# Sample rows transposed by DMA inside SBUF in place of TensorE

## The diff under test

The 8 transposes and the two copies of each sample go. SyncE issues two DMA transposes for each sample instead, each of 128 rows by 512 float16 columns, from `v` to `xt`, both in SBUF. They wait for the high and low parts of the sample, and for the scores that last read this half of `xt`; the scores wait for them. SyncE issues them in slot c for sample c + 2, ahead of that slot's loads and stores that wait for the attention sum. The columns of `v` are reordered so that the four blocks of 128 lie side by side, `xt` becomes 288 columns wide, and the high parts wait for the transposes that read the same buffer of `v` four samples earlier. The order of all other work in the slots is kept.

```diff
-ONE, HI, HALF, HI2, LO2, LO1, VW = 1, 2, 194, 258, 322, 386, 514
+ONE, HI, HALF, LO2, HI2, LO1, VW = 1, 2, 194, 258, 322, 386, 514
+XW = 288
-        xt = sb("xt", [128, 2, 4, S + 1], F16, actx)
+        xt = sb("xt", [128, 2, 4, XW], F16, actx)
@@ SyncE
+            def turn(n):
+                b = n % 2
+                if not valid(n, NB):
+                    return
+                eng.wait_ge(vhi_ready, 3 * (n + 1))
+                eng.wait_ge(vlo_ready, 2 * (n + 1))
+                if after(n, 2):
+                    eng.wait_ge(qk_done, n - 1)
+                for a in range(2):
+                    eng.dma_start_transpose(xt[:, b, :, 128 * a:128 * a + 128],
+                                            v[:, n % 4, a, HI:VW]).then_inc(xt_there[b], 16)
...
+                turn(c + 2)
                 if valid(i, NB):
                     eng.wait_ge(attn_added, 2 * (i + 1))
@@ TensorE
-            def turn(c):
-                n, b = c, c % 4
...
-                eng.wait_ge(vhi_ready, 3 * (n + 1))
-                eng.wait_ge(vlo_ready, 2 * (n + 1))
...
-                for a in range(2):
-                    for k, src in enumerate(split_columns(v[:, b, a, :])):
-                        mm = eng.transpose(ps_t[a][:, k, :], src, ident[:, :])
-                mm.then_inc(t_done, 1)
             def scores(c):
-                eng.wait_ge(xt_ready, 2 * (n + 1))
+                eng.wait_ge(xt_there[b], 32 * (n // 2 + 1))
@@ slot of TensorE
-                turn(c + 1)
@@ ScalarE
-                eng.copy(xt[:, b, :, 128:256], ps_t[1][:, :, :]).then_inc(xt_ready, 1)
             def high_parts(c):
                     if after(n, 4):
                         eng.wait_ge(oc_done, n - 3)
+                        eng.wait_ge(xt_there[n % 2], 32 * (n // 2 - 1))
@@ VectorE
-                eng.tensor_copy(xt[:, b, :, 0:128], ps_t[0][:, :, :]).then_inc(xt_ready, 1)
```

More of the change, by code:

```diff
@@ L194, in build @@
         ps_a, ps_b, ps_left = bank[0], [bank[1], bank[7]], bank[5]
-        ps_t = [bank[b][:, :].bitcast(F16)[:, 0:512].rearrange("p (k n) -> p k n", k=4) for b in (2, 6)]
         ps_tc = [bank[b][:, :].bitcast(F16)[:, 0:512].rearrange("p (k n) -> p k n", k=4) for b in (6, 2, 3, 4, 5)]
@@ L263, in build @@
         vlo_ready = sem("vlo_ready")
-        t_done = sem("t_done")
-        xt_ready = sem("xt_ready")
+        xt_there = [sem(f"xt_there{b}") for b in range(2)]
         xtc_ready = sem("xtc_ready")
@@ L481, in _ @@
             for _ in range(WARM_UP):
-                warm = eng.transpose(ps_t[0][:, 0, :], ident[:, :], ident[:, :])
+                warm = eng.transpose(ps_tc[0][:, 0, :], ident[:, :], ident[:, :])
             warm.then_inc(warmed, 1)
@@ L529, in spread_peaks @@
                 eng.matmul(ps_peak[:, 128:131], ones[:, :], diag[:, :], start=True, stop=True).then_inc(w_peaks, 1)
-            def turn(c):
-                n, b = c, c % 4
-                if not valid(n, NB):
-                    return
-                eng.wait_ge(vhi_ready, 3 * (n + 1))
-                eng.wait_ge(vlo_ready, 2 * (n + 1))
[L538 to L541, removed]
-                for a in range(2):
-                    for k, src in enumerate(split_columns(v[:, b, a, :])):
-                        mm = eng.transpose(ps_t[a][:, k, :], src, ident[:, :])
-                mm.then_inc(t_done, 1)
             def split_columns(r):
-                return r[:, HI:HI + 128], r[:, LO1:VW], r[:, HALF:LO2], r[:, HI2:LO1]
+                return r[:, HI:HI + 128], r[:, HI + 128:LO2], r[:, LO2:LO1], r[:, LO1:VW]
             def product(out, X, t0, t1, s0, s1):
                 eng.matmul(out, X[:, 0, t0:t1], X[:, 0, s0:s1], start=True, stop=False)
[L554 to L557, removed]
+                eng.matmul(out, X[:, 0, t0:t1], X[:, 3, s0:s1], start=False, stop=False)
+                eng.matmul(out, X[:, 3, t0:t1], X[:, 0, s0:s1], start=False, stop=False)
+                eng.matmul(out, X[:, 1, t0:t1], X[:, 2, s0:s1], start=False, stop=False)
+                eng.matmul(out, X[:, 2, t0:t1], X[:, 1, s0:s1], start=False, stop=False)
             def weighted(out, hi, lo, row, first, last):
@@ L563, in weighted @@
                     eng.matmul(out, lo, row[:, ONE:HALF], start=False, stop=False)
-                eng.matmul(out[:, 129:D + 1], hi, row[:, LO2:LO1], start=False, stop=False)
+                eng.matmul(out[:, 129:D + 1], hi, row[:, LO2:HI2], start=False, stop=False)
                 return eng.matmul(out[:, 1:129], hi, row[:, LO1:VW], start=False, stop=last)
@@ L574, in scores @@
                     eng.wait_ge(masks_ready, 8)
+                    eng.wait_ge(c_kept, NC)
                 if after(n, 1):
@@ L684, in fc1_products @@
                     eng.wait_ge(w_low, 2)
-                    eng.wait_ge(xt_ready, 2 * NB)
                 X = xt2[:, b]
@@ L801, in _ @@
             eng.copy(vcp[:, :, HI:HALF], xc32[:, :, :]).then_inc(c_hi, 1)
[L802 to L811, removed]
-                eng.copy(xt[:, b, :, 128:256], ps_t[1][:, :, :]).then_inc(xt_ready, 1)
+            eng.activation(vcp[:, :, HALF:LO2], xc32[:, :, 128:D], ACT.Copy, scale=0.5).then_inc(c_hi, 1)
+            eng.copy(vcp[:, :, HI2:LO1], xc32[:, :, 128:D]).then_inc(c_hi, 1)
             def exponents(c):
@@ L848, in high_parts @@
                         eng.wait_ge(oc_done, n - 3)
+                        eng.wait_ge(xt_there[n % 2], 32 * (n // 2 - 1))
                     eng.copy(v[:, b, :, HI:HALF], x32[:, c % 2, :, :]).then_inc(vhi_ready, 1)
-                    eng.activation(v[:, b, :, HALF:HI2], x32[:, c % 2, :, 128:D], ACT.Copy,
+                    eng.activation(v[:, b, :, HALF:LO2], x32[:, c % 2, :, 128:D], ACT.Copy,
                                    scale=0.5).then_inc(vhi_ready, 1)
-                    eng.copy(v[:, b, :, HI2:LO2], x32[:, c % 2, :, 128:D]).then_inc(vhi_ready, 1)
+                    eng.copy(v[:, b, :, HI2:LO1], x32[:, c % 2, :, 128:D]).then_inc(vhi_ready, 1)
             mid_slot = {LN_SLOT: lambda: scale_weights(0), LN_SLOT + 1: lambda: high_weights(0),
@@ L859, in slot @@
             def slot(c):
-                keep_columns_b(c + 1)
                 if c in mid_slot:
@@ L1015, in low_parts @@
                                   ALU.subtract).then_inc(vlo_ready, 1)
-                eng.tensor_tensor(v[:, b, :, LO2:LO1], x32[:, c % 2, :, 128:D], v[:, b, :, HI + 128:HALF],
+                eng.tensor_tensor(v[:, b, :, LO2:HI2], x32[:, c % 2, :, 128:D], v[:, b, :, HI + 128:HALF],
                                   ALU.subtract).then_inc(vlo_ready, 1)
@@ L1122, in split_rows_c @@
                 low, cols, high = ((slice(LO1, VW), slice(0, 128), slice(HI, HI + 128)),
-                                   (slice(LO2, LO1), slice(128, D), slice(HI + 128, HALF)))[part]
+                                   (slice(LO2, HI2), slice(128, D), slice(HI + 128, HALF)))[part]
                 eng.wait_ge(c_hi, 1)
@@ L1227, in slot @@
                 statistics_there(c + 2)
-                keep_columns(c + 1)
                 aggregate(c + 2, 0)
@@ L1263, in first_slots @@
                     keep_c()
-                    keep_columns(0)
                     normalise(n)
```

## The program it belongs to

```python
h = _L0_tok_ref(x, W, b)                       # patches (196 per sample, K = 768) to D = 192
h = jnp.concatenate([h, txt], axis=1)          # 32 samples, S = 273 rows of 192
h = h + _L0_attn_ref(_layernorm(h))            # below
h = h + _L0_ffn_ref(_layernorm(h), ...)        # 192 -> 768 -> 192, class rows routed apart

def _L0_attn_ref(x):
    scores = jnp.einsum('bsd,btd->bst', x, x) / jnp.sqrt(jnp.float32(D))
    scores = jnp.where(causal[None, :, :], scores, NEG)
    attn = jax.nn.softmax(scores, axis=-1)
    return jnp.einsum('bst,btd->bsd', attn, x)
```

## Baseline

| | before |
|---|---|
| time, median of 3 | 492.64 us |
| profiled execution, its own time | 488.95 us |
| its span | 487.1 us |
| PE busy | 448.8 us (92%) |
| PE weight loads | 373.7 us (77%) |
| DVE busy | 323.7 us (66%) |
| ACT busy | 263.7 us (54%) |
| POOL busy | 176.7 us (36%) |
| DMA | 39.31 MB, mean 81 GB/s |
| PE busy, 120 to 140 us | 19.05 of 20 us |
| DVE, ACT, POOL busy, 120 to 140 us | 13.16, 9.50, 6.35 us |

### Profiler output for the unedited kernel

How to read it: one execution, slowest core, us unless ns; L and a number is a source line. 1 busy time by engine, 2 the same in 40 slices (tenths; PEclk the granted TensorE clock), 3 DMA queues, 4 the chain that set the end, 5 groups by cost and what they waited for, 6 DMA issues and landing times.

```text
span 487.1 us, 10974 instructions
## 1 busy us (share of the span) xinstructions
PE 448.8 (92%) x4154; PEld 373.7 (77%) x4154; DVE 323.7 (66%) x928; ACT 263.7 (54%) x523; POOL 176.7 (36%) x283
## 2 busy tenths in 40 slices
PE   7598999999999988977989999999999999998995
PEld 7488888888898877864657968867977777776775
DVE  0767666666665678876779855763667777788552
ACT  1244444444444466447865674674377766645670
POOL 2423333333333236677153513322333334435100
PEclk9999999999999999999999989999999999999998
DMA  7653333433333322000398100000000000000001
GB/s 251 227 188 90 110 114 109 114 118 106 111 111 101 107 84 72 9 11 6 87 241 299 70 1 32 34 2 34 34 2 34 34 33 34 34 34 34 32 28 54
DMA packets 16931, 39.31 MB, mean 81 GB/s; under 512 B 2781, under 2 KB 7393, under 8 KB 16559
## 3 DMA queue, kind: packets, MB, share of 16 engines
q1 hardware_dynamic: 16879, 38.62, 25.3%
HBM read 30.66 MB, written 7.94 MB: 79 GB/s over the span
## 4 chain that ended last, share of the span: by engine, by line
PE 52%; issue 2%; ACT 0%; DVE 0%; ACTq 0%; DVEq 0%
PE bank L720 7%; PE bank L722 7%; PE bank L721 7%; PE bank L695 5%; PE bank L696 5%; PE bank L697 5%; PE bank L699 5%; PE bank L698 5%; PE bank L671 2%; PE bank L774 2%; PE bank L757 1%; PE bank L755 1%; PE bank L561 0%; DVE x L1197 0%; PE bank L544 0%
## 5 line engine op out<-in xcount | busy, mean ns | idle before, releaser
L1364 DVE SCALAR_TENSOR_TENSOR glo<-g,up,ghi 128x512 f16<-128x512 f32 (+2 forms) x108 | 83.3, 779 | 53.8 <-ACT ghi L900 53.7
L891 ACT ACTIVATE g<-bank,b_sb,down 128x512 f32<-128x512 f32 (+2 forms) x108 | 80.9, 752 | 60.5 <-PE bank L699 53.5
L720 PE MATMUL bank<-w2hi,ghi 128*128 128x192 f16 (+2 forms) x414 | 101.9, 246 | 0.0
L721 PE MATMUL bank<-w2lo,ghi 128*128 128x192 f16 (+2 forms) x414 | 101.8, 246 | 0.0
L722 PE MATMUL bank<-w2hi,glo 128*128 128x192 f16 (+2 forms) x414 | 101.8, 246 | 0.0
L900 ACT ACTIVATE ghi<-g,up 128x512 f16<-128x512 f32 (+2 forms) x108 | 75.1, 698 | 0.0
L488 PE MATMUL bank<-wtok_sb,xa_sb 128*128 128x192 f32 x384 | 69.4, 331 | 2.0 <-DVE hs L1153 2.0
L849 ACT CAST v<-x 128x384 f16<-128x384 f32 x32 | 16.4, 512 | 89.2 <-DVE x L1197 89.2
L488 PEld LDWEIGHTS bank<-wtok_sb,xa_sb 128*128 128x128 f32 x384 | 61.7, 190 | 2.3 <-issue 2.3
L1039 POOL TENSOR_TENSOR v<-x,v 128x512 f16<-128x512 f32 (+2 forms) x18 | 20.5, 1136 | 84.8 <-ACT v L883 84.8
L561 PE MATMUL bank<-v,pp 128*128 128x193 f16 x160 | 37.1, 247 | 8.3 <-issue 6.5
(11 more groups left out here) (196 smaller groups left out, 1045.1 us busy)
## 6 DMA issues: line engine op xcount, KB each, us to landing
xa_sb<-in_xa SPq DMA_DIRECT2D x32, 384.0 KB, 3.2
xb_sb<-in_xb SPq DMA_DIRECT2D x16, 384.0 KB, 3.1
out_ab<-h SPq DMA_DIRECT2D x16, 384.0 KB
ain_sb<-in_ain SPq DMA_DIRECT2D x2, 1440.0 KB, 12.6
aout_sb<-in_aout SPq DMA_DIRECT2D x1, 2880.0 KB, 20.7
hs<-in_txtb SPq DMA_DIRECT2D x32, 45.0 KB
attn_c<-ac SPq DMA_DIRECT2D x32, 25.6 KB
w1st<-in_fc SPq DMA_DIRECT2D x1, 768.0 KB, 5.9
```

The source lines that it names most:

```text
L720: eng.matmul(out, hi, w2hi[:, q, :], start=(q == 0), stop=False)
L721: eng.matmul(out, hi, w2lo[:, q, :], start=False, stop=False)
L891: eng.activation(g32[:, q % 3, 0:N], ps_f1[q % 3][:, 0:N], ACT.Gelu, bias=b1_sb[:, q:q + 1], scale=down[:, 0:1]).then_inc(gelu_done, 1)
L1364: eng.scalar_tensor_tensor(glo[:, c % 2, q, 0:N], g32[:, q % 3, 0:N], up[:, 3:4], ghi[:, c % 2, q, 0:N], ALU.mult, ALU.subtract).then_inc( ...
```

## On the chip

Slower: a run takes 1.9% more time than it did.

The changed kernel took 503.76 us (median of 4 runs, 499.34 to 509.25) against 493.21 us for the kernel before beside it: ratio 1.0189, 95% interval 1.0099 to 1.0278, so it is slower, by about 10 us.

What follows compares the result with a forecast made beforehand. It took a nearly full TensorE and a ring of small steps, 6.16 us a slot, to bind the 32 slots. About 0.3 us less in some 28 slots gives 8 us, so 485 us, range 474 to 515.

Steps and rivals of the forecast that it cites:

- What bounds the slots: In the 32 slots, TensorE nearly full and a ring of small steps bind at once, at 6.16 us a slot.
- the ring alone: VectorE, GpSimd and ScalarE steps between the exponents' last passes: without the 0.42 us copy, about 5.75 us a slot.
- The transposes' length in quiet: From low parts to landed transposes, ahead of the scores: estimated 3 to 5 us a pair, likeliest 4.
- slack: In the new DMA ring over two slots, up to 3.8 us of transposes are free; at 4.6 us the gain is gone.
- 0.3 us less in each of some 28 slots: With transposes of likeliest 4 us, a slot takes about 5.85 us; some 28 slots give 8 us.
- The way to the other side: Pair takes 6 us by slow SyncE issue or patch loads; slot 6.85 us, end near 514 us; slower by over 1%: 0.38.

## Looking back

### Why the prediction was wrong

The prediction had 485 us and a gain; the measured time, 503.76 us, is a loss of 10 us. It lies inside the stated range of 474 to 515 us, which was wide enough for either sign.

**What bounds the slots: right.** A ring of VectorE, GpSimd and ScalarE steps, which closes once a slot, held a slot at 6.16 us, and VectorE's copy of the transposed rows, 0.42 us, was to come out of it. Without the copy a slot in which nothing comes between takes 5.83 to 5.91 us. With one of the two transposes left out such slots take 5.68 and 5.82 us in turn, on the average the 5.75 us that the prediction had for the ring alone.

**The transposes' length in quiet: right, in part by luck.** The forecast was 3 to 5 us, likeliest 4, for the pair of DMA transposes of a sample, of which 3.8 us were slack on the way from the low parts of the rows to the scores. Measured from the low parts to the scores (the lag), it is 3.8 to 3.9 us: 1.25 us until SyncE can issue the second transpose, and 2.5 us from that issue to its landing. The estimate started from a plain transfer of 72 KB that landed in 1.8 us, and no trace of the kernel before had a transpose by DMA, so that it came so near is in part luck.

**The step that failed: 0.3 us less in each of some 28 slots.** The prediction took the likeliest length of one pair for that of all pairs. The lag in quiet uses up the whole slack, so that everything that comes between lengthens the slot. In 17 of the 32 pairs a transpose took over 3.0 us to land, not 2.5, and a slot of samples 2 to 19 took 6.53 us, where 5.87 was to be had and 6.16 was the time before. The main cause of the measured outcome is this lag without room on the path to the scores: TensorE waited 33.2 us for the transposed rows, where it had waited 0.7 us. With only the first of the two DMA transposes issued, a lag of 2.58 us and all other traffic kept, the kernel took 486.96 us, 0.9915 of before, and a slot of samples 2 to 19 took 5.82 us with the patch and instruction loads still there. That run also halves the bytes and SyncE's issue time, so it shows that the length is the cause, not which half of it.

**The way to the other side was named, its cause only in part.** The prediction had a lag of 6 us on every slot, by slow issue or behind patch loads, and 514 us. A pair was late behind patch loads (5.25 us with two issued 1 us ahead), but with all patch loads of the slots left out the changed kernel still took 500.92 us. What remained were instruction loads, which the prediction does not have: one packet that took 1.46 us on a DMA engine made a transpose land 4.2 us after its issue, not 2.5. This is read from the trace without patch loads, in which each of the six late pairs behind the first sample has such a load while its second transpose moves, and the six loads at other times delayed none. In the changed kernel the six longest periods of samples 2 to 19 have one too. No run took the instruction loads away.

**Two terms were missing.** The start: the first two pairs come while weights and patches are being loaded, their transposes land 3.8 to 6.4 us after their issue, TensorE stands 6.9 us for the first scores, and sample 1 ends 4.6 us later than before. And the clock: its mean over the profiled execution was 0.968, before 0.990. After a stall of 2.9 us TensorE was granted 0.50 of its clock for over 3 us, and a lag 1.8 us too long cost 3.2 us; about the same lag at a clock of 1.00 cost 1.85 us. With the wait of the odd samples below 20 filled by transposes of the identity, the clock stayed at 1.00 from 40 to 170 us, where it had fallen once, but a slot of samples 2 to 19 still took 6.28 us, and the time, 500.18 us, is no clear gain over 503.76 us. So the late transposes carry most of the loss in these samples; what the clock's falls cost over the whole kernel is open; my estimate from the two means is 11 us at most.

### What to carry to other kernels

Before moving work to a DMA, compare its length in quiet with the slack of the chain of steps that it joins, and forecast a gain only if room is left for what shares the DMA engines: here 3.8 us in quiet against 3.8 us of slack lost 10 us, and 2.6 us against the same slack won 4.5 us. An engine that is freed (10.5 us of VectorE's work here) gives nothing if the work comes back as a wait ahead of the same product. Reordering the issues on the queue is no sure cure: with the pair ahead of the patch loads the kernel took 506.68 us, since the small loads behind them became late in turn.

### What the runs showed of the hardware

- A DMA transpose of 128 by 512 float16 inside SBUF holds SyncE for 1.25 us, where an ordinary load of 384 KB holds it for 0.36 us; it lands 2.5 us after its issue on a quiet queue, and its burst runs at about 200 to 228 GB/s. The Trainium skill, in "Advanced Engine Details and Errata", section "X-Bar Transpose (TRN2)", has transpose DMAs as fast as regular ones, and expects 350 to 400 GB/s. These traces don't agree for this size: 228 GB/s at most in the quiet bursts, while slices of 0.14 us with patch loads in them reach 455 GB/s.
- An instruction load of 16 KB that takes 1.46 us on one DMA engine can hold back the landing of a whole transpose: 501 of its packets had started within 0.9 us, and the rest came behind the load at about 9 GB/s, so that it landed after 4.2 us. The kernel before has 33 instruction loads of 16 KB in 487.1 us, and no engine waits for a DMA in its slots.
- Small transfers issued behind a late transpose stall SyncE too: an issue of 0.33 us took 1.30 us.
- TensorE's granted clock fell to 0.50 (1.2 GHz) by the end of waits of 2.35, 2.92 and 2.30 us (up to 42.55, 63.34 and 114.56 us of the changed kernel without patch loads). It did not fall after waits of 3.03 us in the same run (up to 129.64 us) or of 3.04 and 2.43 us in the changed kernel (up to 115.95 and 128.93 us). So the length of one wait does not tell by itself whether the clock falls.
